# Attention groups rebuilt around stacking by DMA, with the mask of the scores by key moved from TensorE to GpSimd

**Profiler page.** How to read it: one execution, slowest core, us unless ns; L and a number is a source line. 1 busy time by engine, 2 the same in 40 slices (tenths; PEclk the granted TensorE clock), 3 DMA queues, 4 the chain that set the end, 5 groups by cost and what they waited for, 6 DMA issues and landing times. The chain is left out here.

```text
span 1760.8 us, 28716 instructions
## 1 busy us (share of the span) xinstructions
PE 1488.8 (85%) x8544; PEld 947.0 (54%) x8545; DVE 856.0 (49%) x2371; ACT 591.8 (34%) x1331; POOL 416.1 (24%) x513
## 2 busy tenths in 40 slices
PE   4599999999986999997999998098787874897993
PEld 2255555555545555554666666055555564655662
DVE  5777777777754411111222222538676774522223
ACT  1367777777761210011222221031212210212331
POOL 0011111111100060001222221133333341064772
PEclk9789999999998899998999999599999996699997
DMA  8000000000001400002111110520000000501235
GB/s 334 1 2 0 0 0 0 0 0 0 0 1 55 166 1 0 0 0 72 38 37 36 36 36 27 177 102 1 0 1 1 1 1 1 158 1 54 95 96 179
DMA packets 36260, 75.21 MB, mean 43 GB/s; under 512 B 8780, under 2 KB 20876, under 8 KB 34060
## 3 DMA queue, kind: packets, MB, share of 16 engines
q1 hardware_dynamic: 25900, 51.94, 8.4%
q0 software_dynamic: 10304, 22.59, 4.2%
HBM read 56.86 MB, written 17.64 MB: 42 GB/s over the span
## 5 line engine op out<-in xcount | busy, mean ns | idle before, releaser
L403 DVE TENSOR_REDUCE attn_mx<-attn_bank_s 128x1 f32<-128x128 f32 (+3 forms) x512 | 236.9, 482 | 94.0 <-PE attn_bank_s L517 92.7
L469 ACT ACTIVATE attn_PT<-attn_bank_e 128x256 f32<-128x256 f32 (+3 forms) x512 | 205.4, 433 | 81.2 <-PE attn_bank_e L530 80.8
L1175 PE MATMUL m0r_gu<-m0w_up,m0r_xgT 128*128 x468 | 175.2, 524 | 0.0
L515 PE MATMUL attn_bank_s<-attn_KT,attn_QT 72*128 72x128 bf16 (+3 forms) x512 | 149.1, 311 | 9.9 <-DVE attn_mx L403 1.4
L528 PE MATMUL attn_bank_e<-attn_QM,attn_KT 75*128 75x256 bf16 (+3 forms) x512 | 150.8, 304 | 2.8 <-ACT attn_PT L469 1.3
L973 PE MATMUL m0s_gu<-m0s_XT,m_w_shared_gu 128*128 (+1 forms) x320 | 141.1, 602 | 0.0
L1175 PEld LDWEIGHTS m0r_gu<-m0w_up,m0r_xgT 128*128 128x128 f32 x468 | 86.4, 191 | 77.4 <-issue 75.4
L1125 DVE TENSOR_TENSOR m0r_h<-m0r_silu,m0r_gu 128x640 f32<-128x640 f32 x39 | 32.0, 821 | 184.4 <-ACT m0r_silu L1099 184.4
L517 PE MATMUL attn_bank_s<-maskq,identb 128*128 128x128 bf16 x512 | 111.8, 224 | 0.0
L530 PE MATMUL attn_bank_e<-maskk,identb 128*128 128x128 bf16 x512 | 111.5, 221 | 0.0
L515 PEld LDWEIGHTS attn_bank_s<-attn_KT,attn_QT 72*128 72x128 bf16 x512 | 49.4, 98 | 99.1 <-DVE attn_mx L403 64.9
(11 more groups left out here) (291 smaller groups left out, 2914.4 us busy)
## 6 DMA issues: line engine op xcount, KB each, us to landing
m0w_up<-m_up SPq DMA_DIRECT2D x8, 1280.0 KB, 21.4
m1w_up<-m_up SPq DMA_DIRECT2D x4, 1408.0 KB, 13.7
m0r_pair<-m_y SPq DMA_DIRECT2D x16, 256.0 KB, 3.5
m1r_pair<-m_y SPq DMA_DIRECT2D x16, 256.0 KB, 3.9
m_w_down_early<-m_down SPq DMA_DIRECT2D x4, 768.0 KB, 6.8
m_w_down_early<-m_down SPq DMA_DIRECT2D x4, 704.0 KB
m_w_shared_gu<-m_shared_gu SPq DMA_DIRECT2D x2, 1280.0 KB, 7.5
X<-L_attn_x SPq DMA_DIRECT2D x4, 512.0 KB, 5.8
```

The costliest lines, as they stand in the source:

```text
L403: dve.tensor_reduce(mx[:, n:n + 1], bank_s[n % 2][:, 0:(i + 1) * P], AX_X, ALU.max).then_inc(s["max_made"], 1)
L469: act.activation(PT[:, j % 2, a, 0:S - j * P], bank_e[a % 2][:, 0:S - j * P], ACT.Exp, scale=SCALE).then_inc(s["p_made"], 1)
L515: pe.matmul(bank[:, 0:(i + 1) * P], QT[0:COMB, a, i * P:(i + 1) * P], KT[0:COMB, parity, 0:(i + 1) * P], start=True, stop=False)
L1175: mm = pe.matmul(gu[:, i, 0:n], xgT[:, u % 2, c * P:(c + 1) * P], W["up"][:, bass.ds(e, 1), c, col:col + n].rearrange("p a n -> p (a n)"), ...
```

**Starting point.**

| what | value |
| --- | --- |
| time, median of 3 runs (lowest to highest) | 1762.43 us (1761.83 to 1762.71) |
| span of the profiled execution | 1760.8 us |
| busy in the span: PE / DVE / ACT / POOL | 1488.8 / 856.0 / 591.8 / 416.1 us |
| busy from 300 to 400 us (groups): PE / DVE / ACT / POOL | 97.96 / 78.51 / 77.21 / 15.48 us |
| granted TensorE clock from 300 to 400 us | 1.00 of full speed (2.4 GHz) |
| granted TensorE clock from 70 to 90 us | 0.50 (1.2 GHz), PE busy 8.90 of 20 us |

**Computes.**

```python
N_HEADS, N_KV_HEADS, HEAD_DIM = 32, 8, 8          # N_REP = 4, bs = 4, seq_len = 512
q = (x @ wq.T).reshape(bs, seq_len, N_HEADS, HEAD_DIM).transpose(0, 2, 1, 3)
k = (x @ wk.T).reshape(bs, seq_len, N_KV_HEADS, HEAD_DIM).transpose(0, 2, 1, 3)
v = (x @ wv.T).reshape(bs, seq_len, N_KV_HEADS, HEAD_DIM).transpose(0, 2, 1, 3)
q = _apply_rope(q, cos, sin)
k = _apply_rope(k, cos, sin)
k = jnp.repeat(k, N_REP, axis=1)
v = jnp.repeat(v, N_REP, axis=1)
attn = jnp.einsum('bhqd,bhkd->bhqk', q, k) * SCALE
causal = jnp.triu(jnp.ones((seq_len, seq_len), dtype=bool), k=1)
attn = jnp.where(causal, -jnp.inf, attn)
attn = jax.nn.softmax(attn, axis=-1)
out = jnp.einsum('bhqk,bhkd->bhqd', attn, v)
out = out.transpose(0, 2, 1, 3).reshape(bs, seq_len, D_MODEL)
return out @ wo.T
```

**Patch.** The parts of a group's four query heads and of its key lie side by side, so that one set of four matmuls ("T") turns them together. They are written to DRAM once per pair of groups, and DMAs read them back stacked ("L"), with a ring of three pairs. The negated maxima are split into parts by GpSimd ("P"), turned ("M"), and taken through DRAM into the last three rows of the queries ("MR"). Reductions and exponentials handle several heads in one instruction where they fit a bank, eleven of each per group in place of sixteen, with three banks each. The mask by key is no matmul: after the last exponential of a block of keys, GpSimd writes zeros over the masked half of the four diagonal squares with one affine_select ("C"), and the product with the values ("V") waits for it. The slots are unrolled instead of looped. The weights m0w_up are loaded during the shared experts of the first mixture instead of at the start. Of the old bodies, the diff below shows only GpSimd's as removed lines.

```diff
-        values = shop.sb("values", [P, GROUPS, ST, HD])
+        values = shop.sb("values", [P, GROUPS, ST, 32])
         attention_projections(nc, X, W, consts, ln, heads, values)
-        attention_groups(nc, consts, heads, values)
+        attention_groups(nc, consts, heads, values, W["scratch"])
         attention_output(nc, X, W, consts, heads, ln["halves"])
...
-        "p (b v h t k c) -> p b v h t k c", b=B, v=NKV, h=REP + 1, t=ST, k=PARTS)
-    vals = values[:].rearrange("p (b v) t c -> p b v t c", b=B)
+        "p (b v t h k c) -> p b v t h k c", b=B, v=NKV, h=REP + 1, t=ST, k=PARTS)
+    vals = values[:].rearrange("p (b v) t c -> p b v t c", b=B)[:, :, :, :, 0:HD]
...
+        @block.gpsimd
+        def _(pool):
+            pool.memset(values[:], 0.0).then_inc(columns, 1)
+            pool.wait_ge(columns, 1)
+            pool.memset(values[:, :, :, HD:HD + 1], 1.0).then_inc(columns, 1)
...
+            act.wait_ge(columns, 2)
...
+SLOT = [("E", 0, 0), ("C", 3, -1), ("T", 0, 6), ("S", 0, 2), ("S", 1, 2), ("E", 1, 0), ("V", 3, -1), ("O", 0, -1), ("S", 2, 2),
+        ("E", 2, 0), ("M", 0, 1), ("L", 0, 5), ("L", 1, 4), ("MR", 0, 1), ("S", 3, 2), ("E", 3, 0), ("C", 0, 0), ("N", 0, -1),
+        ("S", 4, 2), ("E", 4, 0), ("S", 5, 2), ("E", 5, 0), ("V", 0, 0), ("S", 6, 2), ("E", 6, 0), ("S", 7, 2), ("E", 7, 0),
+        ("C", 1, 0), ("S", 8, 2), ("E", 8, 0), ("S", 9, 2), ("E", 9, 0), ("V", 1, 0), ("C", 2, 0), ("S", 10, 2), ("E", 10, 0),
+        ("P", 0, 2), ("V", 2, 0)]
+
+
+S_UNITS = [(0, 0, 4), (1, 0, 2), (1, 2, 4), *((2, a, a + 1) for a in range(REP)), *((3, a, a + 1) for a in range(REP))]
+
+
+E_UNITS = [*((0, a, a + 1) for a in range(REP)), *((1, a, a + 1) for a in range(REP)), (2, 0, 2), (2, 2, 4), (3, 0, 4)]
+UNITS = 11
+E_ENDS = [4, 8, 10, 11]
+ROWS = PARTS * HD
+STACK = PARTS * ROWS
+QW = STACK + PARTS
+BANKS_S = BANKS_E = 3
+RING = PTS = 3
+LOADS = 8
+
+
...
+        SQ = sb("SQ", [W5, 2, 2, S], BF16)
+        QT = sb("QT", [QW, RING, REP, 2, S], BF16)
+        KT = sb("KT", [QW, RING, 2, S], BF16)
+        neg = sb("neg", [P, 2, HT])
+        rest = sb("rest", [P, HT])
+        nm = sb("nm", [P, 2, PARTS, HT], BF16)
+        NT = sb("NT", [PARTS * HT, 2, P], BF16)
+        PT = sb("PT", [P, PTS, REP * S])
         O = sb("O", [P, S])
         rden = sb("rden", [P, ST, REP])
-        bank_t = [ps(f"bank_t{i}", [P, S]) for i in range(2)]
-        bank_s = [ps(f"bank_s{i}", [P, S]) for i in range(2)]
-        bank_e = [ps(f"bank_e{i}", [P, S]) for i in range(2)]
+        bank_s = [ps(f"bank_s{i}", [P, S]) for i in range(BANKS_S)]
+        bank_e = [ps(f"bank_e{i}", [P, S]) for i in range(BANKS_E)]
         bank_o = ps("bank_o", [P, S])
-        bank_n = ps("bank_n", [P, ST, P])
-        names = ["ones", "k_stacked", "q_stacked", "v_stacked", "k_turned", "k_out", "q_turned", "q_out", "s_psum",
-                 "max_made", "m_made", "qm_turned", "qm_made", "qm_made_act", "e_psum", "p_made", "av_psum", "o_made", "o_turned",
-                 "rden_made", "ao_made"]
+        bank_x = ps("bank_x", [P, S])
...
+        def slots(step):
+
+            for k in range(-6, GROUPS + 1):
+                for what, n, off in SLOT:
+                    if 0 <= k + off < GROUPS:
+                        step(what, n, k + off)
+
...
+        @block.sync
+        def _(sp):
+            def step(what, n, g):
+                m, half = divmod(g, 2)
+                if what == "M":
+                    sp.wait_ge(s["m_out"], g + 1)
+                    sp.dma_start(scratch["m"][g], NT[:, half, :]).then_inc(m_stored[half], 16)
+                elif what == "MR":
+                    sp.wait_ge(m_stored[half], 16 * (m + 1))
+                    sp.dma_start(QT[STACK:QW, m % RING, :, half, :],
+                                 scratch["m"][g].rearrange("(k a t) n -> k a (t n)", k=PARTS, a=REP)
+                                 ).then_inc(m_stacked[half], 16)
+                elif what == "T" and half == 1:
+                    sp.wait_ge(s["q_out"], g + 1)
+                    sp.dma_start(scratch["q"][m], SQ[:, m % 2].rearrange("p g n -> p (g n)")).then_inc(q_stored[m % 2], 16)
+                elif what == "L" and half == 1:
+                    rows = scratch["q"][m].rearrange("(h r) n -> r h n", h=REP + 1)
+                    done = stacked[m % RING]
+                    if n == 0:
+                        sp.wait_ge(q_stored[m % 2], 16 * (m // 2 + 1))
+                        if m < RING:
+                            sp.wait_ge(s["ones"], 1)
+                        else:
+                            sp.wait_ge(s["p_made"], UNITS * (2 * (m - RING) + 2))
+                    if n == 0:
+                        for x in range(PARTS):
+                            sp.dma_start(QT[x * ROWS:(x + 1) * ROWS, m % RING].rearrange("p a g n -> p a (g n)"),
+                                         rows[:, 0:REP, :]).then_inc(done, 16)
+                    for x in (0,) if n == 0 else (1, 2):
+                        cut = (PARTS - x) * HD
+                        first = x * ROWS
+                        k = KT[:, m % RING].rearrange("p g n -> p (g n)")
+                        sp.dma_start(k[first:first + cut, :], rows[x * HD:ROWS, REP, :]).then_inc(done, 16)
+                        if x:
+                            sp.dma_start(k[first + cut:first + ROWS, :], rows[0:x * HD, REP, :]).then_inc(done, 16)
+
+            slots(step)
...
+            pool.memset(KT[:], 1.0).then_inc(s["ones"], 1)
+            zero = pool.to_reg(0.0)
+
+            def step(what, n, g):
+                if what == "C":
+                    width = S - n * P
+                    diagonal = PT[:, (ST * g + n) % PTS, 0:REP * width].rearrange("p (a n) -> p a n", a=REP)[:, :, 0:P]
+                    pool.wait_ge(s["p_made"], UNITS * g + E_ENDS[n])
+                    pool.affine_select(diagonal, diagonal, [[0, REP], [1, P]], ALU.is_ge, zero, base=0,
+                                       channel_multiplier=-1).then_inc(s["p_masked"], 1)
+                    return
+                if what != "P":
+                    return
+                half, made = g % 2, 4 * g
+                pool.wait_ge(s["max_made"], UNITS * (g + 1))
                 if g >= 2:
-                    pool.wait_ge(s["qm_turned"], UP + REP * (g - 1))
-                k = Ks[:, i, :, 0:COMB].rearrange("p t (a n) -> p t a n", a=PARTS)
-                src = parts[:, g, REP].rearrange("p t k c -> p t (k c)")
-                pool.tensor_copy(k, src.unsqueeze(2).to_broadcast([P, ST, PARTS, PARTS * HD])
-                                 ).then_inc(s["k_stacked"], 1)
-                q = Qs[:, i, :, 0:COMB].rearrange("p h (a b c) -> p h a b c", a=PARTS, b=PARTS)
-                src = parts[:, g, 0:REP].rearrange("p h t k c -> p (h t) k c")
-                for a in range(PARTS):
-                    pool.tensor_copy(q[:, :, a], src[:, :, a, :].unsqueeze(2).to_broadcast([P, HT, PARTS, HD])
-                                     ).then_inc(s["q_stacked"], 1)
-                if g >= 2:
-                    pool.wait_ge(s["av_psum"], UP + ST * (g - 1))
-                pool.tensor_copy(Vs[:, i, :, 0:HD], values[:, g]).then_inc(s["v_stacked"], 1)
+                    pool.wait_ge(s["m_turned"], g - 1)
+                src, part = neg[:, half], nm[:, half]
+                pool.tensor_copy(part[:, 0], src).then_inc(s["split_made"], 1)
+                pool.wait_ge(s["split_made"], made + 1)
+                pool.tensor_tensor(rest[:], src, part[:, 0], ALU.subtract).then_inc(s["split_made"], 1)
+                pool.wait_ge(s["split_made"], made + 2)
+                pool.tensor_copy(part[:, 1], rest[:]).then_inc(s["split_made"], 1)
+                pool.wait_ge(s["split_made"], made + 3)
+                pool.tensor_tensor(part[:, 2], rest[:], part[:, 1], ALU.subtract).then_inc(s["split_made"], 1)
+
+            slots(step)
...
+            def step(what, n, g):
+                if what == "S":
+                    i, a0, a1 = S_UNITS[n]
+                    at = UNITS * g + n
+                    if n == 0 and g >= 2:
+                        dve.wait_ge(s["split_made"], 4 * (g - 1))
+                    dve.wait_ge(s["s_psum"], at + 1)
+                    dve.tensor_reduce(neg[:, g % 2].rearrange("p (a i) -> p a i", i=ST)[:, a0:a1, i],
+                                      by_head(bank_s[at % BANKS_S], a1 - a0, (i + 1) * P), AX_X, ALU.max,
+                                      negate=True).then_inc(s["max_made"], 1)
...
+            def step(what, n, g):
+                if what == "E":
+                    j, a0, a1 = E_UNITS[n]
+                    at, width = UNITS * g + n, S - j * P
+                    if ST * g + j >= PTS:
+                        act.wait_ge(s["av_psum"], ST * g + j - PTS + 1)
+                    act.wait_ge(s["e_psum"], at + 1)
+                    act.activation(PT[:, (ST * g + j) % PTS, a0 * width:a1 * width], bank_e[at % BANKS_E][:, 0:(a1 - a0) * width],
```

(155 more changed lines are left out.)

260 lines of the change are left out of this document (30 added, 230 removed), and 9 rows, old and new, of tables (DVE_STAGE, STAGE).

**Estimate beforehand.** TensorE was taken as nearly always occupied: 13.3 - 2.6 - 1.7 = 9.0 us per group, 10.2 with select waits. 32 x 10.2 + 20 = 346 us instead of 427, 81 less: 1681 us, range 1640 to 1735.

**Effect.** Change in run time: -4.3%.

| kernel | median, us | lowest to highest | ratio to the kernel before, 95% interval |
| --- | --- | --- | --- |
| before | 1762.13 | 1760.42 to 1762.71 | 1 |
| changed | 1686.64 | 1686.12 to 1688.55 | 0.9568 (0.9551 to 0.9586) |

The kernel is 75.5 us faster. First the head of the page of the changed kernel, then its stretch from 300 to 400 us (each engine's busy time, its instructions in brackets, the granted clock, DMA share and GB/s), where the kernel before had PE 97.96, DVE 78.51, ACT 77.21 and POOL 15.48.

A forecast was written before the change was run, and what follows sets the result against it.

The forecast's parts named there:

- TensorE sets the pace, and columns taken from it come off the path.: Group stage: TensorE nearly always occupied; dropping 16 mask and 31 turning matmuls, 0.055 us apart, gives back 2.6 us per group.
- With a third bank most of the 2.1 us per group of waiting for a maximum goes, 1.7 us.: Score matmuls wait 2.1 us per group for one of two banks; a third bank removes 1.7 us of it.
- VectorE's relief: VectorE loses twelve splits and two 0.68 us copies per group; eleven reductions take 6.9 us, the division about 0.5 us.
- The select: 1.2 us each, 1.2 us of waits per group.: GpSimd zeroes the diagonal before the values: 1.2 us per select, four per group, showing about 1.2 us of waits per group.
- 10.2 us per group: Forecast time of one group: 9.0 us after the savings, plus about 1.2 us of waits for the zeroed diagonal.
- The stacking through DRAM is mostly hidden, and filling costs 20 us.: Stacking mostly hidden several slots ahead; filling the pipeline costs two slots without exponentials, about 20 us.
- 427 us: Group stage of the kernel before: 32 groups at 13.3 us each, forecast to fall to 346 us.
- The later load of the expert weights is hidden.: Expert weights loaded later should be hidden behind the shared experts; no size given.
- The strongest way to slower: Select nearer 3 us: GpSimd needs 13 us per group and sets the pace; about 1775 us; slower given 0.10.

**Why the prediction was right.**

The forecast was 1681 us, and the kernel takes 1686.64 us, 75.5 us less than before: faster, for the most part for the reasons given. That it came within 6 us is partly luck, because errors of its terms cancelled.

The main cause is that a group of the attention takes 10.67 us in the middle of the stage in place of 13.33 us. The stretch from the first to the last exponential fell with it from 424.9 to 340.8 us, by two things shown on the chip. One is 31 turning matmuls per group that TensorE no longer does: put back alone they cost 33 us (1719.06 us). The other is that VectorE and ScalarE take several heads in one instruction: with one head per instruction and two banks of scores ahead of each in place of three, TensorE's matmuls unchanged, the kernel took 1757.68 us, a ratio of 0.9953 to the kernel before, which leaves 8 us of a gain of 75. A third bank recovers part of that without the larger instructions (1714.09 us).

- *TensorE sets the pace, and columns taken from it come off the path.* Right. Sixteen mask matmuls per group cost 26 us (1684.6 against 1658.73 us with and without them in the changed kernel), 0.051 us each; the prediction took 0.055 us, where its two rows give 0.053. For the turns it was too high: 33 us measured where 31 x 0.055 us x 32 groups gives 55 us. With the turns put back TensorE waited less for the select (3.5 in place of 6.4 us in 100 us), so part of them stood where it had been waiting.
- *With a third bank most of the 2.1 us per group of waiting for a maximum goes, 1.7 us.* The size came out near, the cause was half named, and the wait that was to go is mostly still there. The larger instructions and the third bank together are worth 1.58 us per group (12.25 us in the middle of the stage with two banks and one head per instruction, 10.67 us in the changed kernel), 51 us over 32 groups; about 10 us more came from the start of the stage, where that kernel's granted clock was still 0.50 from 105 to 130 us and the changed one's 0.99. The larger instructions do it without the bank: with two banks and the larger instructions a group took 10.66 us and the kernel 1690.67 us, ratio 0.9567 as against 0.9568. The third bank does part of it without the larger instructions: 11.37 us, 1714.09 us. With one head in each of two banks, 0.49 us of VectorE's work for two heads of 128 columns was followed by a wait of 0.2 to 0.3 us on either side until the answer came. This fits banks that hold too little work for the time of the answer; the 0.70 us per group that small instructions still cost with three banks may also be a price of each instruction, which no run separated. The wait for a maximum fell only from 2.1 to 1.5 us per group, and with two banks and the larger instructions it was 1.9 us while a group took the same time, so the row of that wait was no measure of the gain.
- *VectorE's relief.* The prediction counted VectorE's time and took nothing off its sum for it. Rightly: 1.35 us of reductions added per group on VectorE left the time at a ratio of 0.9566.
- *The select: 1.2 us each, 1.2 us of waits per group.* The select takes 0.635 us, half of the estimate, which came from an operation with two inputs. It costs 0.8 us per group in the middle of the stage, 25 us in all, and 31 us by the ratios with and without it. The detour over GpSimd therefore costs what it saves: with the mask on TensorE the rebuilt kernel took 1684.6 us, ratio 0.9547 (0.953 to 0.9564) against 0.9568 (0.9551 to 0.9586). The prediction's 10.2 us per group held both, 0.9 us gained from the matmuls and 1.2 us lost in waits, so it said as much without drawing it out.
- *The stacking through DRAM is mostly hidden, and filling costs 20 us.* The first was right: from 200 to 300 us of the changed kernel TensorE shows no wait for these transfers. The second was too much: from the end of the projections to the first exponential it took 22.3 us before and 28.7 us after, so 6.4 us more, in which the first score matmul waits 5.7 us for the stacked keys, with 1.9 us more at the end of the stage. The old form had a filling of its own, which the prediction counted within its 427 us. This error of about 12 us hid that the stretch gives 10.65 us per group where 10.2 us was forecast, 14 us over 32 groups.
- *The later load of the expert weights is hidden.* It was: its eight transfers were issued from 498.7 to 505.0 us and landed within 25.4 us each, and their first user starts at 731.4 us. The later stages are 3.8 us longer in all, and the start is 4.0 us shorter.
- *The strongest way to slower*, a select of 3 us that makes GpSimd set the pace, did not come about: GpSimd is busy for 32 of 100 us. (By its own terms, 13 us per group and 20 us of filling, it would have given 1771 us and not 1775.)

What stays open is why the rebuilt form with the old turns, banks and units takes 10 us longer in that stretch than the kernel before (13.61 against 13.33 us per group); its parts were not tried one by one. ScalarE's relief and the unrolling of the loop were not tried alone either; with turns, banks and units put back together the whole gain is gone, so they can hold a gain only where another part of the rebuilding costs as much.

**What to carry to other kernels.**

Where two engines answer each other through PSUM, count the work that the banks hold ahead of the consumer in microseconds, not in banks: filling each of two banks with several small tiles and consuming them in one instruction saved 1.6 us per group here, a third bank for the small tiles 0.9 us, and a third bank on top of the larger instructions nothing. Compare such kernels by a group in the middle of the stage as well as by the whole: the beginning, at half the granted clock, differed by itself. Work taken from the engine that sets the pace and put on an idle one is only worth the difference between its price there and the new wait in front of its user, and here that difference was nothing. Before a kernel is credited to the change in its name, put that part back alone: the move of the mask was none of the 75 us that could be told from nothing.

**What the runs showed of the hardware.**

An affine_select over 128 x 512 float32 elements, four squares with a stride, takes GpSimd 0.635 us (128 instructions, 633 to 639 ns), about half of an addition of two tensors of that size, 1.22 us on average. The reductions of VectorE that read PSUM meanwhile kept their time: 682 ns before, 683 ns after.

One memset on GpSimd seems to have held VectorE up; this was seen once, and the memset was not varied. At the start of the projections GpSimd zeroes the enlarged tile of values in 3.51 us, and the first normalisation of VectorE, SBUF to SBUF and begun in the same moment, took 3.61 us instead of 0.41 us. The rows are the timeline of GpSimd and VectorE of the changed kernel, and the durations of all sixteen normalisations:

```profile
15.31 3.51 POOL L186 MEMSET attn_values<- 128x4096 f32 x1 [14.81 <-POOLq L73]
...
15.36 4.66 DVE L205 TENSOR_SCALAR proj_xn<-X,mean_var,rstd 128x256 f32<-128x256 f32 x4 [1.68 <-PEq L73]
```

```profile
L205 DVE TENSOR_SCALAR proj_xn<-X,mean_var,rstd x16: 396/406/3610, 15.4 to 58.4; 128x256 f32 x12, 128x256 f32<-128x256 f32 x4
```

The Trainium skill, page "SBUF — State Buffer", section "SBUF: two separate sides", says that VectorE and GpSimd share one pair of ports to SBUF as an exclusive lock for a whole instruction, which a VectorE operation takes in a two-port mode, or with two SBUF inputs against a GpSimd operation that reads SBUF, and that VectorE's own pair waits on nobody. The trace agrees with both: the normalisation ended at 18.97 us, just after the memset's end at 18.82 us, and reductions out of PSUM kept 683 ns beside the selects. Which mode the normalisation ran in, no run here shows.

The granted clock also fell in the middle of the stage in one trace. In the kernel without a mask by key TensorE waited 1.7 us for the transfer of the maxima and was busy for 2.29 of the 4 us from 188 to 192 us; the granted clock was 0.50 (1.2 GHz) from 192 to 200 us, and the two groups there took 12.44 and 13.27 us in place of 9.87 us.
